# Attention steps in pairs beside a Strassen-like second layer: one burst of scores and value products, and two banks in place of three

## The diff under test

The steps of attention go in pairs (k, 16 of them in a block, one every 112 matmuls). At the head of a pair TensorE does, back to back, the products with v of the two steps of the pair before and the scores of both steps of this pair; the scores have four banks (2 to 5). The transposes of the two steps come after 52 and after 84 matmuls. The sums of a group use banks 0 and 1 alone, which change places from group to group. VectorE and ScalarE work by pairs too: four row maxima, then c12 or u3, then both normalisations; the weight steps of block 0 and the layer norm of the next block are placed anew, and `form_S2` is done in two halves. TensorE's wait for the last copy of v (`a_v`) stands at the first product with v instead of before the first scores. In the last of the eight parts of the first layer, q and k come ahead of the layer-one tiles.

```diff
 H11, T1, H21, H22, T2, T3, T4 = range(7)
 PRODUCTS = [("M1", 0, True, H11), ("M6", 1, True, T2), ("M2", 0, False, H21), ("M7", 1, False, T3),
-            ("M5", 2, True, T1), ("M4", 1, False, T4), ("M3", 2, False, H22)]
+            ("M5", 0, True, T1), ("M4", 1, False, T4), ("M3", 0, False, H22)]
 M1, M6, M2, M7, M5, M4, M3 = range(7)
 HF = 16 * 256
...
+            elif g < 7:
+                entries += [(b, "w0", g), (b, "qk", g)]
             else:
-                entries += [(b, "w0", g), (b, "qk", g)]
+                entries += [(b, "qk", g), (b, "w0", g)]
             if g in (3, 7):
                 entries += [(b, "v", g // 4 * 2), (b, "v", g // 4 * 2 + 1)]
...
             t = 4 * g
-            for kind in QK_SPLIT if b == 0 else QK_MIXED:
+            for kind in QK_SPLIT if b == 0 or g == 7 else QK_MIXED:
                 if kind == "f":
...
+    def ln_tile(b, k, part):
+        t, r = divmod(k - part, 4)
+        return [4 * (b + 1) + t] if b + 1 < NB and r == 0 and t >= 0 else []
+    def f1_bank(s, which):
+        return (s + which) % 2
     def key_parts(b, i):
...
                 for hh in range(2):
-                    if n:
-                        e.wait_ge(v_ttr, 2 * n - 1 + hh)
-                    else:
-                        wait_bank(4 + hh)
+                    bk = 2 + 2 * (n % 2) + hh
+                    wait_bank(bk)
                     o = hh * 64
                     for buf, kcol, scol, w in key_parts(b, i):
-                        ins = e.matmul(ps[4 + hh][:, scol:scol + w],
+                        ins = e.matmul(ps[bk][:, scol:scol + w],
                                        qT[o:o + 64, c * 512 + i * 128:c * 512 + i * 128 + 128],
                                        kT[buf][o:o + 64, c * 512 + kcol:c * 512 + kcol + w],
                                        start=True, stop=True)
                     ins.then_inc(p_sc, 1)
+                    bank_free[bk] = (v_ttr, 2 * n + hh + 1)
             def prob_transposes(b, p):
                 n = 32 * b + p
                 f = first_col(b, p % 4)
                 e.wait_ge(a_p, n + 1)
                 e.wait_ge(v_p, n + 1)
-                if n:
-                    e.wait_ge(a_pt, n)
                 wait_bank(6)
                 for hh in range(2):
                     for o in range(f, 384, 128):
                         ins = e.transpose(ps[6][:].bitcast(F16)[:, hh * 384 + o:hh * 384 + o + 128],
                                           Pb[n % 2][:, hh * 384 + o:hh * 384 + o + 128], ident[:])
                 ins.then_inc(p_pt, 1)
+                bank_free[6] = (a_pt, n + 1)
             def attend(b, p):
                 c, i = divmod(p, 4)
                 n = 32 * b + p
                 f = first_col(b, i)
                 e.wait_ge(a_pt, n + 1)
+                if p == 0:
+                    e.wait_ge(a_v, 8 * b + 8)
                 if i == 0:
                     wait_bank(7)
                 for o in range(f, 384, 128):
...
                         ins.then_inc(p_qk, 1)
                         bank_free[bk] = (v_rope, 16 * b + 2 * j + isk + 1)
                 e.wait_ge(v_rope, 16 * b + 16)
-                e.wait_ge(a_v, 8 * b + 8)
                 for s in range(NSG):
                     n1 = NSG * b + s
                     for q in range(224):
                         j, ab, kc = q // 32, q % 32 // 16, q % 16
-                        name, bk, opens, form = PRODUCTS[j]
-                        p, first = 4 * s + q // 56, q % 56
+                        name, which, opens, form = PRODUCTS[j]
+                        bk = f1_bank(s, which)
+                        k, first = 2 * s + q // 112, q % 112
                         if first == 0:
-                            scores(b, p)
-                        if first == 1 and p:
-                            prob_transposes(b, p - 1)
-                        if first == 2 and p >= 2:
-                            attend(b, p - 2)
-                        if first == 8:
-                            for t in range(4):
-                                if b + 1 < NB and p == LN_SLOT[t] + 2:
-                                    ln_transposes(4 * (b + 1) + t, 3)
+                            if k:
+                                attend(b, 2 * k - 2)
+                                attend(b, 2 * k - 1)
+                            scores(b, 2 * k)
+                            scores(b, 2 * k + 1)
+                        if first == 20:
+                            for t in ln_tile(b, k, 3):
+                                ln_transposes(t, 6)
+                        if first == 52:
+                            prob_transposes(b, 2 * k)
+                        if first == 84:
+                            prob_transposes(b, 2 * k + 1)
                         if ab == 0 and kc == 0:
                             if b:
                                 n = at[b, "w1", 7 * s + j]
...
                                 e.wait_ge(v_w1, w1(s, W_A11))
                                 w = ring[at[0, "A11", s] % NR][:].bitcast(F8)
                             elif j == M6:
-                                e.wait_ge(a_S2, s + 1)
+                                e.wait_ge(a_S2, 2 * s + 2)
                                 w = wS2[:].bitcast(F8)
                             elif j == M2:
                                 e.wait_ge(v_w1, w1(s, W_A12))
...
                                     wait_bank(0)
                                     e.wait_ge(a_main, m0(b, 31) + 1)
                                 else:
-                                    e.wait_ge(a_c11, n1)
+                                    e.wait_ge(v_c21, n1)
                             elif j == M6:
                                 if s == 0:
                                     wait_bank(1)
                                     e.wait_ge(v_T, 32 * (b + 1))
                                 else:
-                                    e.wait_ge(v_c21, n1)
+                                    e.wait_ge(v_c12, n1)
                             elif j == M2:
                                 e.wait_ge(a_q1, n1 + 1)
                             elif j == M7:
                                 e.wait_ge(v_u2, n1 + 1)
                             elif j == M5:
-                                if s == 0:
-                                    wait_bank(2)
-                                else:
-                                    e.wait_ge(v_c12, n1)
+                                e.wait_ge(a_c11, n1 + 1)
                             elif j == M4:
                                 e.wait_ge(v_u3, n1 + 1)
                             else:
...
                                        stop=ab == 1 and kc == 15, skip_group_check=not opens)
                         if ab == 1 and kc == 15:
                             ins.then_inc(p_w1, 1)
-                bank_free[0] = (a_c11, NSG * (b + 1))
-                bank_free[1] = (v_c21, NSG * (b + 1))
-                bank_free[2] = (v_c12, NSG * (b + 1))
+                bank_free[f1_bank(NSG - 1, 0)] = (v_c12, NSG * (b + 1))
+                bank_free[f1_bank(NSG - 1, 1)] = (v_c21, NSG * (b + 1))
                 for half in range(2):
                     for kg in range(4):
                         j = 4 * half + kg
...
                             elif tt == 3:
                                 ins.then_inc(p_kg, 1)
                         if half == 0 and kg == 0:
-                            prob_transposes(b, 31)
                             attend(b, 30)
-                        if half == 0 and kg == 1:
                             attend(b, 31)
-                            for bk in (4, 5):
-                                bank_free[bk] = (v_ttr, 64 * b + 64)
-                            bank_free[6] = (a_pt, 32 * b + 32)
                         if kg == 2:
...
                 e.activation(pr, pr, AF.Copy, scale=rec[:, 2 * (n % 2):2 * (n % 2) + 1]).then_inc(a_p, 1)
-            def form_S2(s):
+            def form_S2(s, half):
+                cols = slice(2048 * half, 2048 * half + 2048)
                 e.wait_ge(v_w1, w1(s, W_Y))
                 if s:
                     e.wait_ge(p_w1, pw(0, s - 1, M6))
                     e.wait_ge(s_stS2, 16 * s)
-                e.activation(wS2[:].bitcast(F8), wS4[s % 2][:], AF.Copy, bias=-3.0, scale=2.0, saturate=False).then_inc(a_S2, 1)
+                e.activation(wS2[:, cols].bitcast(F8), wS4[s % 2][:, cols], AF.Copy, bias=-3.0, scale=2.0,
+                             saturate=False).then_inc(a_S2, 1)
...
                         e.copy(vv[b % 2][:, tt * 1024 + half * 512:tt * 1024 + half * 512 + 512],
                                ps[6 + tt % 2][:]).then_inc(a_v, 1)
-                if b == 0:
-                    form_S2(0)
-                    form_S4(0, 0)
-                for p in range(32):
-                    s = p // 4
-                    for j in range(4):
```

(163 more changed lines are left out.)

## The computation

```python
# per sequence: x is 2048 x 1024
xn = layernorm(x)
# attention: 16 heads of 64, rotary embedding on q and k, window of 250 positions
q, k, v = split(xn @ in_proj_w.T)            # 1024 -> 3 * 1024
q, k = rope(q), rope(k)
scores = q @ k.T * 64 ** -0.5                # masked to 0 <= t - s < 250
s = (softmax(scores) @ v) @ out_proj_w.T
# feed-forward with weights of +1 and -1
h = s0 * (concat(xn, -xn) @ W0); h = relu(h) * 2     # 2048 -> 4096
h = s1 * (h @ W1);               h = relu(h) * 2     # 4096 -> 4096
g = silu(s2 * (h @ W2))                              # 4096 -> 1024
out = x + s * g
```

## Where the time went without the edit

| what | value |
|---|---|
| median of 3 runs | 1639.32 us (1638.99 to 1640.2) |
| the profiled execution | 1639.8 us, span of its slowest core 1638.2 us |
| TensorE matmuls busy | 1599.0 us, 98% |
| VectorE, ScalarE busy | 703.1 us (43%), 645.5 us (39%) |
| the same from 120 to 345 us (block 0, second layer, for the most part) | TensorE 219.42, VectorE 150.29, ScalarE 151.84 of 225.00 us |
| granted TensorE clock | 0.996 to 0.998 of full (2.4 GHz) on all cores |
| share of the chain that ended last | PE 95%, DMA 3%, DVE 1% |
| 54 feed-forward matmuls in a row | start at 628.29 us, the next instruction at 634.29 us |

### Profiler output for the unedited kernel

How to read it: one execution, slowest core, us unless ns; L and a number is a source line. 1 busy time by engine, 2 the same in 40 slices (tenths; PEclk the granted TensorE clock), 3 DMA queues, 4 the chain that set the end, 5 groups by cost and what they waited for, 6 DMA issues and landing times.

```text
span 1638.2 us, 33284 instructions; the slowest of 8 cores (1633.6 to 1638.2 us)
## 1 busy us (share of the span) xinstructions
PE 1599.0 (98%) x12160; PEld 1074.5 (66%) x12160; DVE 703.1 (43%) x1663; ACT 645.5 (39%) x1232; POOL 51.9 (3%) x100
## 2 busy tenths in 40 slices
PE   3999999999999999999999999999999999999998
PEld 1446888884444888887444588888644468888853
DVE  4877666641256333333145533333215543233322
ACT  2226676661122545543122345455202234444421
POOL 0000000000000000000000000000010000000000
PEclk9999999999999999999999999999999999999999
DMA  8874756654654444345655434434565534334452
GB/s 211 192 193 156 251 200 208 219 180 127 156 116 103 148 150 134 125 144 141 154 123 109 129 130 142 142 122 139 128 154 129 116 120 138 123 124 130 124 134 78
DMA packets 68957, 239.36 MB, mean 146 GB/s; under 512 B 8256, under 2 KB 8384, under 8 KB 68800
## 3 DMA queue, kind: packets, MB, share of 16 engines
q1 hardware_dynamic: 57024, 195.29, 36.1%
q0 software_dynamic: 11776, 41.95, 14.1%
HBM read 228.82 MB, written 41.94 MB: 165 GB/s over the span
## 4 chain that ended last, share of the span: by engine, by line
PE 95%; DMA 3%; DVE 1%; issue 1%; SPq 1%; ACT 0%; DVEq 0%; ACTq 0%
PE ps L652 48%; PE ps L676 14%; PE ps L552 13%; PE ps L579 7%; PE ps L529 3%; PE ps L565 3%; PE ps L497 2%; PE ps L512 2%; PE ps L481 2%; DMA k0b<-k0b 2%; DMA ring<-k 1%; PE ps L466 0%; DVE wS L901 0%; SPq L380 0%; DVE wS L915 0%
## 5 line engine op out<-in xcount | busy, mean ns | idle before, releaser
L652 PE MATMUL ps<-h,ring 128*128 128x256 f16 x6400 | 764.2, 273 | 2.5 <-DVE ring L897 2.4
L652 PEld LDWEIGHTS ps<-h,ring 128*128 128x128 fp8e4 x6400 | 616.5, 98 | 99.8 <-issue 21.4
L747 ACT ACTIVATE P<-T,mng 128x384 f16<-128x384 f32 (+2 forms) x256 | 149.9, 586 | 279.1 <-DVE mng L1073 279.1
L1073 DVE CUSTOM_DVE_ANT_0 T<-ps,mask 128x384 f32<-128x384 f32 (+2 forms) x256 | 126.4, 530 | 308.7 <-PE ps L481 308.3
L552 PE MATMUL ps<-xn,ring 128*128 128x512 f16 x1024 | 230.1, 379 | 0.0
L676 PE MATMUL ps<-ring,h 128*128 128x512 fp8e4 x1024 | 224.4, 379 | 0.0
L801 ACT ACTIVATE h<-ps,sg 128x512 f16<-128x512 f32 x128 | 87.9, 687 | 247.2 <-PE ps L552 247.2
L552 PEld LDWEIGHTS ps<-xn,ring 128*128 128x128 fp8e4 x1024 | 100.2, 98 | 120.8
L676 PEld LDWEIGHTS ps<-ring,h 128*128 128x128 f16 x1024 | 99.5, 98 | 118.8
L579 PE MATMUL ps<-xn,ring 128*128 128x512 f16 x512 | 124.0, 389 | 9.4 <-DVE qT L1015 6.6
L780 ACT COPY PT<-ps 128x768 f16<-128x768 f16 (+2 forms) x128 | 94.4, 738 | 22.8 <-PE ps L497 22.8
(11 more groups left out here) (70 smaller groups left out, 1130.2 us busy)
## 6 DMA issues: line engine op xcount, KB each, us to landing
ring<-w1s SPq DMA_DIRECT2D x168, 512.0 KB, 3.7
ring<-wp POOLq DMA_DIRECT2D x64, 512.0 KB, 6.3
ring<-k SPq DMA_DIRECT2D x64, 512.0 KB, 4.2
w1s<-ring SPq DMA_DIRECT2D x32, 512.0 KB, 7.1
w1s<-wS SPq DMA_DIRECT2D x24, 512.0 KB, 6.9
ring<-w0s SPq DMA_DIRECT2D x24, 512.0 KB, 5.1
xb<-x SPq DMA_DIRECT2D x16, 512.0 KB, 5.8
ob<-x POOLq DMA_DIRECT2D x32, 256.0 KB, 4.7
```

The lines of the kernel that those rows point to most:

```text
L652: ins = e.matmul(ps[bk][:, ab * 256:ab * 256 + 256], w[:, (ab * 16 + kc) * 128:(ab * 16 + kc) * 128 + 128], h1[:, form * HF + kc * 256:for ...
L747: e.activation(Pb[n % 2][:, cs], Tb[n % 2][:, cs], AF.Exp, bias=mng[:, col:col + 1], scale=-1.0, accum_out=sums[:, col:col + 1]).then_inc( ...
L1073: e.tensor_tensor_reduce(Tb[n % 2][:, hh * 384 + f:hh * 384 + 384], ps[4 + hh][:, f:384], mask[:, f:384], scale=-0.125, scalar=3.0e38, op0 ...
```

## Measured

Change in run time: -2.5%.

The kernel now takes 1598.83 us in the median (before, beside it: 1639.32 us), a ratio of 0.975 with a 95% interval of 0.9733 to 0.9766: 40.5 us less, where 18 us less were forecast. Some executions of the kernels in this study were disturbed by a slower state of the chip; ratios leave those out, and where a median contains them the text works from the ratio.

The account below looks back on a forecast made before the run. TensorE, busy 98% of the span, was taken to bound the kernel. 1639.3 - 18 (burst) - 3 (wait on v) + 2 (new stalls) = 1620; it predicted 1621 us, range 1614 to 1630.

Parts of the forecast that it names:

- What bounds the kernel: Whole kernel: TensorE, busy 98% at full granted clock; the change pays only through its time per attention step and few waits.
- The sum for the burst: Second layer: fixed parts paid once per pair of steps, 0.32 us, counted as 0.28; 18 us over 64 pairs.
- the slow matmul ahead of the products: Second layer: single feed-forward matmul before the products with v, 0.20 us instead of 0.11; 0.09 us saved per pair.
- the "usual" 0.11 us: Second layer: time taken as normal for one feed-forward matmul, against 0.20 us for the one ahead of the products.
- The cost of going from products to scores directly: In the burst: the direct change may give up to 0.1 us back; 0.28 us per pair counted instead of 0.32.
- The wait on v: First scores of each block: wait on copied v, 3.7 us in all, moves behind 112 matmuls and gives 3 us.
- 2 us of new stalls: First block: VectorE and ScalarE also form weights; c12 and weight steps near their deadlines with two banks cost 2 us.
- The busy share of VectorE and ScalarE, 67%: First block: each about 67% busy while also forming weights, given with the estimate of 2 us of new stalls.
- The fear of the other side: VectorE 0.5 us late for M6's bank at 32 groups, first-block weight chains stalling 10 us: about 1644 us; slower, chance 0.06.

## Afterwards

### Why the direction was right and the size was not

- **The main cause.** TensorE loses about 0.11 us at each change between the full 128x128 tile and a half one (products with v, 128x64; scores, 64x128), and at the change from one kind of half tile to the other. Two steps of attention had eight such changes and have three now. It is shown by the kernel after the change with only its burst cut into four groups, one feed-forward matmul between each two: it took 1633.55 us against 1598.83, so 34.7 us (33.6 by the ratios to before) of the 40.5 us gained were lost again, while pairs, banks and the work of the other engines stayed. It is shown from the other side by the kernel before with only the products put directly ahead of the scores: 1628.24 us against 1640.95 beside it, 12.7 us for one change fewer in each of 120 steps, 0.106 us each. That it is the tile and not the number format shows in the first layer of the kernel before, where matmuls with bf16 and with fp8 weights follow each other on the full tile at 0.216 us each, without a loss.

- **What bounds the kernel: right.** The prediction had the change pay only through TensorE's time per step of attention and its few waits. TensorE is busy 98% of the span before and after, and its busy time fell by 38.3 us. That it doesn't idle is not the same as that it streams: lost time at a change of tile shape stands in the records as time of the matmuls around it.

- **The sum for the burst: the step that failed.** The prediction counted 0.12 us for the products, 0.11 for the scores and 0.09 for the slow matmul ahead of the products, 0.32 us per pair, less 0.04 for going straight from products to scores, and so 18 us in 64 pairs; the burst gave nearly twice that. The measured period of a pair fell from 14.44 to 13.89 us, 0.55 us; the second layer became 8.2 us shorter in each of blocks 1 to 3, and as much in block 0 if its other gains are taken off, 4 x 8.2 = 32.8 us. The 0.12, the 0.11 and the 0.09 were right: of two slow matmuls ahead of products in a pair one is left, ahead of the burst. What was missed is the same loss ahead of the scores, twice a pair: it was hidden in a run of 54 feed-forward matmuls, whose 6.00 us were read as 0.111 us each. After the change a run of 52 that ends at transposes has 0.109 each. The 0.11 us that belonged to the end of the run had been spread over it, and the "usual" 0.11 us against which other matmuls were judged contained it. Three changes into a half tile are gone, not one: 3 x 0.10 + 0.12 + 0.11 = 0.53 of the 0.55 us.

- **The cost of going from products to scores directly: right to name, wrong to subtract.** The prediction took off 0.04 us for it. It is one change like any other (about 0.11 us), and was already counted, since the fixed part of the scores was kept once. With one feed-forward matmul put between products and scores the kernel took about 1605.8 us, some 6 or 7 us more, and that matmul took 0.21 us in place of 0.11.

- **The Trainium skill on this.** TensorEngine Tiling (Array Packing), Key Properties, says that a change of the tiling mode, not of the tile alone, drains TensorE. By that rule the trace agrees: transposes at the full tile enter and leave a run of feed-forward matmuls at no cost (6 in 0.33 us, 0.055 each), while either kind of half tile costs about 0.11 us on each side. The page has no price. That the loss is a drain is its word; the runs show when it is paid and how much.

- **The wait on v: gone, but its gain was lost elsewhere in three of four blocks.** The prediction counted 3 us for moving TensorE's wait for the last copy of v. It was 0.93 us of idling in each block, and TensorE no longer waits there. Put back, with the rest of the start of the second layer, it cost 1.4 us in each of blocks 1 to 3, since the scores behind it also take longer. But in blocks 1 to 3 a new wait of 1.3 us on `kT` appeared, in the last part of the first layer, where q and k now come ahead of the layer-one tiles and k finds its bank not yet read; so from the third layer of one block to the second of the next nothing was gained (168.4 us before and 168.3 after, from block 0 to 1). No run took the new order of q and k away alone.

- **Block 0: the forecast said 2 us of new stalls, and there were none.** Block 0 gained about 7 us beyond its burst in the traced cores: the first feed-forward matmul starts 3.0 us earlier, two waits on probabilities of 2.2 us are gone, and the first 32 feed-forward matmuls take 3.50 us and not 5.15. With the start of the second layer put back as before (the wait on v ahead of the scores, the weight steps behind the last forms) the kernel took 1608.32 us, some 9 us more; about 5 of them are in block 0, the others are the wait on v in blocks 1 to 3. The busy share of VectorE and ScalarE, 67%, said nothing on this; what mattered was the wait on the weight steps at the first matmul, which the trace before the change shows.

- **The fear of the other side: it didn't come.** The prediction feared that VectorE would be late with c12, which frees the bank of the second product of a group (M6). VectorE does four row maxima (1.9 us) and then c12 ahead of M6, and M6 never waited.

The sum, by the traces of the slowest cores: 32.8 us from the burst, 1.7 us from the clock, 2.2 us from the waits on probabilities and 3.0 us from the earlier start, 39.7 of the 40.5 us. The small terms differ from core to core: they are a reading of two traces, and only the burst and the start as a whole were measured by runs.

### What to carry to other kernels

Count the changes of tile shape in TensorE's stream, not the groups of small matmuls: here each costs as much as a full feed-forward matmul of 256 columns. Put matmuls of half tiles side by side; transposes on the full tile can stand anywhere in a stream of full-tile matmuls. To price a group, compare runs of different length and different neighbours (52 before transposes, 54 before scores); an average over one run hides what its end cost.

### What the runs showed of the hardware that was not expected

The wait at the start of block 0 cost more than its length. Before the change TensorE idled for 0.93 us, did two score matmuls and idled for 2.45 us more. The windows of before (us, then busy time of PE, PEld, DVE, ACT and POOL, then PEclk, DMA share, GB/s):

```profile
134.00:136.00 2.00, 1.07 (x10) 1.00 (x11) 1.66 (x3) 1.41 (x1) 0.00 (x0) 1.00 0.96 383
136.00:138.00 2.00, 2.00 (x12) 1.42 (x11) 1.79 (x3) 0.37 (x1) 0.00 (x0) 0.53 1.02 416
138.00:140.00 2.00, 2.00 (x14) 1.45 (x12) 2.00 (x7) 2.00 (x4) 0.00 (x0) 0.62 1.02 418
140.00:142.00 2.00, 2.00 (x21) 1.80 (x19) 1.79 (x3) 0.32 (x3) 0.00 (x0) 1.00 0.60 74
```

The granted clock is full (2.4 GHz) until about 136 us, after the idle time is over, and then half (1.2 GHz) for most of 4 us: 12 and 14 matmuls in 2 us where the next window has 21. On this core that cost 1.65 us (5.15 us for the first 32 feed-forward matmuls in place of 3.50). After the change PEclk is 1.00 throughout this stretch, for instance:

```profile
136.00:138.00 2.00, 2.00 (x22) 1.81 (x20) 1.79 (x3) 0.70 (x3) 0.00 (x0) 1.00 1.02 408
```

The kernel with its start put back has the half clock again (0.50 from 138 to 140 us), with nearly the same two idle stretches ahead of it (0.93 and 2.14 us). But the fall doesn't always come. Core 2 of the same execution of the kernel before:

```profile
133.56 3.65 PE L652 MATMUL ps<-h,ring 128*128 128x256 f16 x32 [2.44 <-DVE ring L897]
```

It idled as long (0.93 and 2.44 us), kept the full clock and took 3.48 us for the 32 matmuls (to 137.04); a little later it waited 1.1 us on a probability instead. Of the 24 cores of the three kernels with these two idle stretches (before, before with products and scores adjacent, and after with its start put back), 19 took 5.1 to 5.2 us for these 32 matmuls and 5 took 3.5; of the eight cores of after, which has no such wait, none was slow. So a wait of 3 us in TensorE was worth up to 5 us here, on most cores and not on all.

The change between the two kinds of half tile, from products with v straight to scores, was not free and not double either: 12 products and 4 scores in a row took 0.46 + 0.43 us, of which 0.33 and 0.32 are streaming (6 x 0.055 and 2 x 384 columns at 2.4 GHz).
